# Output stages of a graph network: four buffers for hT and the new hT, loop bodies of four steps

### Which function is being tuned?

```python
out = hm + h
h = relu(batchnorm(out, g_o, b_o)) + h          # the output stage
# next layer:
msg = concat([h[src], h[dst]]) @ WM + bM
```

### Which lines change?

`hT` and `hn` of the output stage get four buffers, each with a semaphore of its own, and the loops whose parts name them take four steps a body in place of two. `rows`, the PSUM tile and `y` stay as they are. `made` starts at 4 and `hn_stored` at 16 on each of four semaphores, so that the first four steps find free buffers. The last stage (`pna_last`) is not touched.

```diff
+    def four(self, name):
+        return [self("%s_%d" % (name, n)) for n in range(4)]
...
-            "mix_biased", "pno_made", "pno_multiplied",
+            "mix_biased", "pno_multiplied",
...
-             "pne_biased": 1, "pne_u_kept": 1, "pno_rows": 4}
+             "pne_biased": 1, "pne_u_kept": 1, "pno_rows": 4, "pno_made": 4}
+FREE_FOUR = {"pno_hn_stored": 16}
...
-                    sp.wait_ge(s, (rep + 1) * ((steps + 1 - h) // 2 * k) + k)
+                    sp.wait_ge(s, (rep + 1) * ((steps + len(pair) - 1 - h) // len(pair) * k) + k)
...
-        hT, y, hn = sb("hT", [P, 2, DC]), sb("y", [P, DC]), sb("hn", [P, 2, DC])
+        hT, y, hn = sb("hT", [P, 4, DC]), sb("y", [P, DC]), sb("hn", [P, 4, DC])
...
-        loaded, hT_in, hn_stored, rows_stored = (n_("w_in"), sems.pair("pno_hT_in"), sems.pair("pno_hn_stored"),
+        loaded, hT_in, hn_stored, rows_stored = (n_("w_in"), sems.four("pno_hT_in"), sems.four("pno_hn_stored"),
...
                     sp.wait_ge(n_("made"), t.n())
-                    sp.dma_start(hT[:, t.h], mem["hT"][:, bass.ds(t.s * DC, DC)]).then_inc(hT_in[t.h], 16)
-                pipeline(sp, None, [(0, load_h, 0)], rep, DSTEPS)
+                    sp.dma_start(hT[:, t.h4], mem["hT"][:, bass.ds(t.s * DC, DC)]).then_inc(hT_in[t.h4], 16)
+                pipeline(sp, None, [(0, load_h, 0)], rep, DSTEPS, body=4)
...
-                    dve.wait_ge(hT_in[t.h], t.slot())
-                    dve.wait_ge(hn_stored[t.h], t.slot())
+                    dve.wait_ge(hT_in[t.h4], t.slot4())
+                    dve.wait_ge(hn_stored[t.h4], t.slot4())
                     dve.wait_ge(n_("multiplied"), t.n())
-                    link(V.scalar_tensor_tensor(hn[:, t.h], y[:], 0.0, hT[:, t.h], ALU.max, ALU.add))
+                    link(V.scalar_tensor_tensor(hn[:, t.h4], y[:], 0.0, hT[:, t.h4], ALU.max, ALU.add))
                     V.sem_inc(n_("made"), 1)
-                pipeline(dve, n_("dve_link"), [(0, make, 2)], rep, DSTEPS)
+                pipeline(dve, n_("dve_link"), [(0, make, 2)], rep, DSTEPS, body=4)
...
-                    pe.wait_ge(n_("made"), t.n() + 2)
+                    pe.wait_ge(n_("made"), t.n() + 4)
...
-                    act.wait_ge(n_("made"), t.n() + 2)
-                    act.dma_start(mem["hT"][:, bass.ds(t.s * DC, DC)], hn[:, t.h]).then_inc(hn_stored[t.h], 16)
+                    act.wait_ge(n_("made"), t.n() + 4)
+                    act.dma_start(mem["hT"][:, bass.ds(t.s * DC, DC)], hn[:, t.h4]).then_inc(hn_stored[t.h4], 16)
...
-                pipeline(act, None, [(0, store_h, 0), (1, keep_rows, 0)], rep, DSTEPS)
+                pipeline(act, None, [(0, store_h, 0), (1, keep_rows, 0)], rep, DSTEPS, body=4)
```

More of the change, by code:

```diff
@@ L98, in _ @@
                         sp.sem_inc(self(name), k)
+                for name, k in FREE_FOUR.items():
+                    if name.startswith(prefixes):
+                        for s in self.four(name):
+                            sp.sem_inc(s, k)
                 for name, k in FREE_DMA.items():
@@ L281 @@
 FREE_SOME = {"mix_mixed": 4, "ate_lane_used": 1, "ate_px_turned": 4, "ate_px": 8, "ate_scanned": 8, "ate_diff": 3,
-             "pne_biased": 1, "pne_u_kept": 1, "pno_rows": 4}
+             "pne_biased": 1, "pne_u_kept": 1, "pno_rows": 4, "pno_made": 4}
+FREE_FOUR = {"pno_hn_stored": 16}
 FREE_DMA = {"att_pay_stored": 16, "att_stored": 64, "ate_stored": 16,
             "atn_xh_stored": 32, "atn_rows_stored": 32, "slo_x1_stored": 32, "slo_hT_stored": 16,
-            "pno_hn_stored": 16, "pno_rows_stored": 32, "end_x2_stored": 32,
+            "pno_rows_stored": 32, "end_x2_stored": 32,
             "sum_stored": 16, "hid_stored": 32, "cou_x3_stored": 32, "cou_rows_stored": 32, "fin_stored": 32}
@@ L2228, in multiply @@
                         last = nc.tensor.matmul(psR[:, t.h, k // 4, k % 4 * 2 * D:(k % 4 + 1) * 2 * D],
-                                                hn[:, t.h, k * P:(k + 1) * P], w[:], start=True, stop=True)
+                                                hn[:, t.h4, k * P:(k + 1) * P], w[:], start=True, stop=True)
                     last.then_inc(n_("multiplied"), 1)
-                pipeline(pe, None, [(0, multiply, 0)], rep, DSTEPS)
+                pipeline(pe, None, [(0, multiply, 0)], rep, DSTEPS, body=4)
             @block.scalar
```

### What does the profiler show before the change?

The page is one execution under the profiler, slowest core; times in us unless marked ns, Lnnn a source line. Parts: engine busy times, 40 slices in busy tenths (PEclk is TensorE's granted clock), DMA queues, the critical chain, the costliest instruction groups (busy, mean ns, idle before and its releaser), DMA issues. The chain is left out here.

```text
span 9563.7 us, 135007 instructions
## 1 busy us (share of the span) xinstructions
PE 4804.6 (50%) x31837; PEld 3620.5 (38%) x31837; DVE 5871.6 (61%) x8523; ACT 2719.5 (28%) x8940; POOL 5421.8 (57%) x5492
## 2 busy tenths in 40 slices
PE   0555614885531188758866886688422344320000
PEld 0442103552320177547745774577222243210000
DVE  6558997886853478658865885688555565321011
ACT  0000002442210166636653665466300000000000
POOL 0776725656767655226613660564077676777777
PEclk9555555655555599979998998899655566555555
DMA  1551003444544444364446445544632343322222
GB/s 42 84 81 23 1 1 74 110 103 110 128 91 80 90 125 125 109 224 130 133 121 213 132 132 168 166 132 117 203 68 62 86 114 92 65 58 39 38 39 38
DMA packets 1000561, 944.81 MB, mean 99 GB/s; under 512 B 534460, under 2 KB 714776, under 8 KB 999886
## 3 DMA queue, kind: packets, MB, share of 16 engines
q1 hardware_dynamic: 422994, 492.57, 17.5%
q0 software_dynamic: 175616, 187.21, 13.6%
q10 hardware_dynamic: 401856, 264.02, 8.8%
HBM read 673.69 MB, written 268.04 MB: 98 GB/s over the span
## 5 line engine op out<-in xcount | busy, mean ns | idle before, releaser
L134 POOL DMA_INDIRECT pne_z<-msg_table,pne_index x1176 | 1175.9, 1000 | 1532.7 <-DMA pne_index<-src_slots 1195.6
L1874 PE MATMUL pne_psH<-pne_w_agg,pne_agg 64*128 64x192 f32 x18816 | 1609.2, 328 | 363.8 <-ACT pne_agg L1925 337.1
L1874 PEld LDWEIGHTS pne_psH<-pne_w_agg,pne_agg 64*128 64x128 f32 x18816 | 1555.9, 190 | 521.7 <-issue 509.9
L1913 ACT ACTIVATE pne_scaled<-pne_psH,slot_scal 128x64 f32<-128x64 f32 x4704 | 1006.3, 348 | 189.9 <-PE pne_psH L1874 189.9
L134 POOL DMA_INDIRECT ate_got<-att_table,ate_index x392 | 396.3, 1011 | 436.6 <-DMA ate_index<-ate_rows 322.0
L134 POOL DMA_INDIRECT hid_raw<-x,hid_index x392 | 391.7, 999 | 426.2 <-DMA hid_index<-src_slots 300.1
L134 POOL DMA_INDIRECT att_got<-pay_rows,att_index x392 | 386.3, 985 | 377.6 <-DMA att_index<-edge_of 251.0
L2705 DVE TENSOR_TENSOR fin_y<-fin_got,fin_dis_s 128x512 f32<-128x512 f32 x49 | 34.0, 693 | 908.1 <-DMA fin_x<-x,fin_slots 908.1
L134 POOL DMA_INDIRECT pne_z<-msg_nodes,pne_index x392 | 389.6, 994 | 287.4 <-DMA pne_index<-src_rows 175.9
L134 POOL DMA_INDIRECT atn_got<-att_scan,atn_index x392 | 413.9, 1056 | 191.6 <-issue 122.7
L134 POOL DMA_INDIRECT cou_got<-table,cou_index x392 | 388.8, 992 | 148.6 <-issue 124.4
(11 more groups left out here) (568 smaller groups left out, 12583.9 us busy)
## 6 DMA issues: line engine op xcount, KB each, us to landing
pne_line<-lines SPq DMA_DIRECT2D x784, 128.0 KB
pne_hT<-hT SPq DMA_DIRECT2D x392, 256.0 KB, 3.9
pne_mask<-mask_dst SPq DMA_DIRECT2D x392, 192.0 KB
mix_hT<-hT SPq DMA_DIRECT2D x112, 448.0 KB, 3.4
pno_hT<-hT SPq DMA_DIRECT2D x84, 448.0 KB, 6.1
hT<-pno_hn ACTq DMA_DIRECT2D x84, 448.0 KB, 6.3
att_scan<-ate_out ACTq DMA_DIRECT2D x98, 280.0 KB, 3.6
att_table<-att_rows ACTq DMA_DIRECT2D x98, 260.0 KB
```

Source lines behind the costliest of these rows:

```text
L134: return pool.indirect_dma_start(out=out, out_offset=None, in_=table, in_offset=bass.IndirectOffsetOnAxis(ap=index, axis=0))
L1874: last = nc.tensor.matmul(psH[:, s, g, j, 0:W], agg[half, t.h, a, cols], w_agg[half, a, :], start=(a == 0), stop=(a == AGGS - 1))
L1913: last = S.activation(scaled[:, s, n, j, g, :], psH[:, s, g, j, c * D:(c + 1) * D], ACT.Copy, scale=scal[:, q, g, col])
```

### What were the times without the change?

| | before |
|---|---|
| time, median of 3 runs | 9560.26 us (9550.29 to 9564.09) |
| time of the profiled execution | 9566.1 us |
| span in its profile | 9563.7 us |
| VectorE busy over the span | 5871.6 us (61%) |
| loads `pno_hT`, issue to landing | 84 of 448 KB, 6.1 us |
| stores of `pno_hn`, issue to landing | 84 of 448 KB, 6.3 us |

### What happened to the run time?

Change in run time: -0.34%.

| | before | after |
|---|---|---|
| time, median | 9561.72 us (7 runs, 9550.29 to 9576.3) | 9528.6 us (7 runs, 9525.6 to 9537.16) |
| ratio | | 0.9966, 95% interval 0.9954 to 0.9978 |
| time of the profiled execution | 9566.1 us | 9528.6 us |
| span in its profile | 9563.7 us | 9526.8 us |
| three output stages | 110.4, 111.9, 111.8 us | 99.2, 100.9, 100.3 us |

The change saves 33 us, 0.34%. A stage is counted here from the start of its first `hn` to the next stage's load of `pne_w_bot`, from starts rounded to 0.1 us, so that a stage can be off by 0.1 us. Before, the three begin at 4106.5, 5005.2 and 5909.7 us. Together they went from 334.1 to 300.4 us, 33.7 us less, where the two spans differ by 36.9 us: the output stages are nearly the whole gain.

The account below looks back on a forecast made before the run. It took the DMA engines, busy for 0.96 to 1.00 at 341 to 352 GB/s, as the bound of the output stages. Savings of 3.5 us a stage, 10.5 us for three, led to 9550 us, range 9530 to 9567.

Parts of the forecast that it names:

- the DMA engines were already full: Output stages: DMA busy for 0.96 to 1.00 at 341 to 352 GB/s, so steps stay at 3.81 us.
- The wait for a landed store: First output stage: the vector engine's 38.4 us wait for hT stores would mostly turn into a wait for loads.
- The start: Start of each output stage: four loads sent at once fill the DMA engines' gap, saving 2 to 3 us a stage.
- the first stretch's lower share: First stretch of the output stage: DMA share 0.96 against 1.00 later leaves 2 us of 50, partly the start's gap.
- The drain after the last step: End of each output stage, after the last step: it keeps its bytes; no gain or loss was put on it.
- Longer loop bodies: Output stage loops with four steps a body: they save little, since no engine is the limit; no size given.
- more transfers in flight might disturb each other: Output stages: rate falls 5% from 352 GB/s, costing 15 us, about 9566 or 9575 us; slower by over 0.2%: 0.09.

Follow-up runs that it names:

- second profile: The kernel before, unchanged, run and profiled once more beside the changed kernel: 9541.51 us, ratio 0.9996.

### Why was the prediction wrong?

The prediction was 9550 us, in a range of 9530 to 9567; measured were 9528.6 us, 33 us below the kernel before where 10.5 us had been forecast. Its direction was right, its size was not: the gain was three times the forecast.

The main cause of the gain: in the kernel before, each of the three output stages ran at the pace of two-buffer loops (load or make, send, wait for the landing, start again), in which the DMA engines were recorded as busy for 0.99 of the time but moved only 354 GB/s. With four buffers in both loops they move 388 GB/s, and the three stages went from 334.1 to 300.4 us. That both are needed was measured: with four buffers for the loads alone the kernel took 9550.51 us against 9551.82 us, with four for the new hT (`hn`) alone 9546.06 us, both ratios with 1 inside their intervals. Their stages were about 8 and 10 us shorter than the 331.8 us of the kernel before in its second profile, where both together give 32 us. These 8 and 10 us rest on one profile each, and the whole time does not show them in full.

Point by point:

- The prediction held that the DMA engines were already full, so that steps would stay as long as before. This step failed. It took a busy share of 0.96 to 1.00 at 341 to 352 GB/s for the ceiling. The packets say otherwise: a packet of 3584 bytes takes 140 ns, but the loads' took 189 ns on average before, since one in ten stood over 200 ns, and a standing packet counts as busy. After, the loads' average is 157 ns. The 21 steps from the seventh to the last took 9.5 us less in the first stage (9.6 and 9.1 us in the others), where the prediction had put nothing. A hint was in reach: single slices of 3 us of the profile of before, at a share of 0.9 or more, already showed up to 396 GB/s. The Trainium skill, "Perfetto Trace Analysis", section "Identifying the Most-Contended Engine", says that for DMA one should look at the utilization of the memory's bandwidth, not at occupancy, because sixteen engines make occupancy misleading. The trace agrees: occupancy moved from 0.99 to 1.02, the rate by 10%. Its section "Roofline" puts the ceiling of a single core at its 16 engines, about 435 GB/s, and about 120% of 358 GB/s in practice; the highest mean over the stages here is 404 GB/s, 113% of 358.
- The wait for a landed store was to turn into a wait for a load. With both loops deepened, as in the change, it did not. With only hn deepened it did just that: 125.6 us of waits for loads in place of 120.6 us for stores. With both, the waits for loads were 9.0 us in all three stages, and 90.2 us were waits for TensorE, which stood behind ScalarE's copies and those behind the landing of the row stores. That these are again two buffers too few was shown by giving the message rows, which ScalarE copies and stores, four as well: 9507.1 us, 44.7 us below the kernel before beside it, at 404 GB/s.
- The start was to gain 2 to 3 us a stage, 3.5 us with what the first stretch's lower share left. The runs bear out the 2 to 3 us: with four buffers for the loads alone, the DMA engines moved 363 GB/s in the first 5 us of the first stage in place of 200, and each stage was 2.0 us shorter than with loop bodies of four alone (324.0 and 330.0 us for three), or 2.6 us shorter than the second profile of the kernel before. So the miss does not lie in this term but in the nothing that was put for the steps.
- The drain after the last step was to keep its bytes. It did not: from the last `hn` to the next stage it took 10.5 us in place of 7.5 us in the first stage, since the last `hn` is now made further ahead of the transfers: 3.4 MB were left to move after it in place of 2.0 MB, by the packets of the traces.
- Longer loop bodies were to save little. Right: with bodies of four steps and two buffers the kernel took 9559.2 us against 9551.82 us, ratio 1.0009 with 1 almost at the edge of its interval (0.9999 to 1.0019).
- The warning that more transfers in flight might disturb each other did not come true: the rate rose from 354 to 388 GB/s, and the stores of hT landed 5.8 us after issue in place of 6.3 us.

What stays open: why a load packet stands. The runs show that it is mostly the first 32 of a load's 128 packets (312 ns on average before, 191 ns after, 296 ns with four buffers for the loads alone), that fewer stand where the loops are deepened together, and that store packets of the same size hardly ever stood. No run shows the reason. Nor did a run give four buffers to the message rows alone, or let `hn` run ahead of the multiplication of two steps back.

### What carries over to other kernels?

A DMA share near 1.0 is no proof of a limit; compare the rate with the best slices of the same stage, and the mean packet time with the usual one of that size. Where a loop waits for a landing, its step cannot be shorter than (work + landing) / buffers: here (1.09 + 6.3) / 2 = 3.7 us with two buffers, by an estimate from the `hn` operation and the landing of its store, against steps of 3.81 us. Where the rate has room, every loop of that length has to be deepened together: the waits name only the one that ends last, and taking that one alone bought 10 us of 32. The next loop in line shows in the first profile after; here it was the loop of the message rows, and deepening that brought 11 us more in the stages (300.4 to 289.3 us).

### What did the runs show of the hardware?

A packet of 3584 bytes took 140 ns, one of 2048 bytes 84 ns and one of 1536 bytes 65 ns, as medians in every one of the eight profiles of this case. The difference of 2048 bytes for 75 ns is 27.3 GB/s an engine, with about 9 ns on top of each packet, just what a 4-byte packet takes. The Trainium skill, "DMA: Bandwidth & Descriptors", section "Where 436 GB/s comes from", gives 16 x 32 bytes x 850 MHz = 435.2 GB/s; the slope here agrees, 16 x 27.3 = 437 GB/s. The same page's section has the memory side, about 358 GB/s, as what binds a transfer between device memory and SBUF; with one core at work the stages of this case went past that, to 388 and 404 GB/s, and the measurement decides. In the kernel before, the first 32 packets of a load took 312 ns on average where the usual one takes 140 ns, and so a recorded share of 0.99 still left a tenth of the rate and more: 354 GB/s, against 388 and 404 GB/s with deeper loops. A recorded share above 1.0 (1.03 at 404 GB/s) shows packets of one engine overlapping.
